# Second cross attention in the forms of the first: float32 scores over 64 rows, half-row transposes, inverse sums read by ScalarE

### Which function is being tuned?

```python
def _layernorm(z): ...            # over the last axis
def rmsnorm(x, w): return x * rsqrt(mean(x * x) + 1e-6) * w

def L0_xattn(ctx, latent):        # ctx (2, 1024, 256), latent (2, 64, 256)
    # 16 query heads, 4 key heads, 64 wide; q and k go through rmsnorm
    attn = softmax(einsum('bkgqd,bksd->bkgqs', q, k)); out = einsum('bkgqs,bksd->bkgqd', attn, v)
    return out @ wo.T

def L1_xattn(q, k, v):            # q (2, 64, 256), k = v = ctx; 16 heads, 16 wide
    def proj(x, W, bias):
        y = einsum('bsd,ed->bse', x, W) + bias
        return y.reshape(b, -1, 16, 16).transpose(0, 2, 1, 3)
    qh, kh, vh = proj(q, Wq, bq), proj(k, Wk, bk), proj(v, Wv, bv)
    scores = einsum('bhqd,bhkd->bhqk', qh, kh) / sqrt(16)
    attn = softmax(scores)
    x = einsum('bhqk,bhkd->bhqd', attn, vh)
    return x.transpose(0, 2, 1, 3).reshape(b, -1, 256) @ Wo.T + bo

x = x + L0_xattn(ctx, _layernorm(x))
x = x + L0_attn(_layernorm(x))        # a scan over the tokens and a feed-forward of 512
x = x + L0_ffn(_layernorm(x))         # 8 experts of 128, top 2
x = x + L1_xattn(_layernorm(x), ctx, ctx)
x = x + L1_attn(_layernorm(x))        # attention among the 64 tokens
x = x + L1_ffn(_layernorm(x))         # 16 experts and a shared one of 128, top 2
```

### Which lines change?

Keys of the second attention are kept as one float32 copy (`kT1`), written by ScalarE alone; all low-part instructions of VectorE go away. The key weights carry 64 columns twice, so that every second 512 keys come out with their two halves of 64 rows exchanged. A tile's two halves of 512 keys can then be multiplied from different halves of the rows, in plain float32, with four heads on 64 rows and zeros in the rows of the other heads (`qT1`); the four masks of the query are written by ScalarE and VectorE, two each. The transposes of the probabilities go by halves of 64 rows, as in the first attention. In both attentions ScalarE reads the spread inverse sums, which VectorE read before.

```diff
@@ -34,8 +34,9 @@
 H0, HK0, D0 = 16, 4, 64
 G0 = H0 // HK0
 H1, D1 = 16, 16
-GRP1 = P // (2 * D1)
 TILES = B * H0 // 2
+K1W = KT * 3 * 64
+KV1W = K1W + D
 FF = 512
 E0, F0 = 8, 128
 E1, F1 = 16, 128
@@ -46,9 +47,9 @@
 ROWS = [("inw", D), ("ffw", D), ("rb", E0),
         ("bo1", D), ("abo", D), ("gb", E1)]
 COLS = [("alog", KT), ("cout", KT), ("dskip", KT), ("b1", E0), ("abq", KT), ("abk", KT), ("abv", KT),
-        ("bk1", KT), ("bv1", KT), ("bq1", H1 * D1 // 64),
+        ("bk1", KT), ("bk1s", KT), ("bv1", KT), ("bq1", 2 * KT),
         ("qnw", 1), ("knw", 1)]
-CONSTS = [("ident", P), ("headmask", GRP1), ("pairmask", 2 * D1), ("theta0", P), ("iota", E1)]
+CONSTS = [("ident", P), ("headmask", 64 // D1), ("pairmask", 2 * D1), ("theta0", P), ("iota", E1)]
 
 
 
@@ -114,16 +116,17 @@
 
         wo0 = new("wo0", [P, 8, D])
         r_k = region(4 * 4 * B * S)
-        kstack = place("kstack", [P, 4, B * S], F32R, r_k)
-
         kT0 = place("kT0", [P, 2, B * S], F32, r_k)
         wdn = place("wdn", [P, E1 + 1, D], F32, r_k)
+
+        kT1 = place("kT1", [P, KT, B * S], F32, r_k)
+        qT1 = place("qT1", [P, B, 4, 64 // D1, T], F32, r_k + 4 * KT * B * S)
         vals = new("vals", [P, NCTX, D])
         r_pt = region(4 * 4 * NKEY * 256)
         pt = place("pt", [P, 4, NKEY, 256], F32, r_pt)
 
         ctx_raw = place("ctx_raw", [P, 4, KT, CHUNK], F32, r_pt)
-        wkv_raw = [place(f"wkv_raw{l}", [P, KT, 512], F32, r_pt + 4 * 4 * KT * CHUNK + l * 4 * KT * 512)
+        wkv_raw = [place(f"wkv_raw{l}", [P, KT, (512, KV1W)[l]], F32, r_pt + 4 * 4 * KT * CHUNK + l * 4 * KT * 512)
                    for l in range(2)]
 
         w1 = place("w1", [P, KT, E0 * F0], F32, r_pt)
@@ -394,18 +389,18 @@
 
             def k1_mm(n):
 
-                ft, keys, bank = k1_piece(n)
+                ft, keys, bank, swap = k1_piece(n)
                 if n == 0:
                     pe.wait_ge(sem("wkv_split1"), 2)
                 if n >= 2:
-                    pe.wait_ge(sem("klo1"), 2 * (n - 1))
+                    pe.wait_ge(sem("kT1"), n - 1)
                 else:
                     pe.wait_ge(sem("pv_read0"), 4)
-                fs = slice(ft * P, (ft + 1) * P)
                 parts = [(wkv_hi[1], ctx_hi), (wkv_lo[1], ctx_hi), (wkv_hi[1], ctx_lo)]
                 for m, (w, x) in enumerate(parts):
                     for k in range(KT):
-                        mm = pe.matmul(bank[:], w[:, k, fs], x[:, k, keys],
+                        at = (3 * ft + swap) * 64
+                        mm = pe.matmul(bank[:], w[:, k, at:at + P], x[:, k, keys],
                                        start=(m == 0 and k == 0), stop=(m == 2 and k == KT - 1))
                 mm.then_inc(sem("k1_mm"), 1)
 
@@ -483,58 +478,44 @@
                                    start=True, stop=True)
                 mm.then_inc(sem("score0"), 1)
 
-            def score(l, i):
-
-                if l == 0:
-                    return score0(i)
+            def score1(i):
+
                 b, r = divmod(i, TILES // B)
                 if i % 8 == 0:
-                    pe.wait_ge(sem("klo1"), i + 8)
+                    pe.wait_ge(sem("kT1"), i // 2 + 4)
                 if i < 2:
-                    pe.wait_ge(sem("q1_lo"), 2 * i + 2)
+                    pe.wait_ge(sem("qT1_act"), i + 1)
+                    pe.wait_ge(sem("qT1_dve"), i + 1)
                 if i >= 2:
-                    pe.wait_ge(sem(f"exp{l}"), i - 1)
-                h = 2 * r
-                grp = h // 4
-                for part in range(2):
-                    for c in range(S // 512):
-                        mm = pe.matmul(scores(l, i)[:, c * 512:(c + 1) * 512],
-                                       qstack[part][:, b, h:h + 2, :],
-                                       kstack[:, grp, b * S + c * 512:b * S + (c + 1) * 512],
-                                       start=(part == 0), stop=(part == 1))
-                mm.then_inc(sem(f"score{l}"), 1)
-
-            def p_turn0(i):
-
-                pe.wait_ge(sem("exp0"), i + 1)
+                    pe.wait_ge(sem("exp1"), i - 1)
+                ft, j = divmod(r, 4)
+                for c in range(S // 512):
+                    at = 64 * ((j // 2 + c) % 2)
+                    mm = pe.matmul(scores(1, i)[:, c * 512:(c + 1) * 512],
+                                   qT1[at:at + 64, b, KT * c + ft, 2 * (j % 2):2 * (j % 2) + 2],
+                                   kT1[at:at + 64, ft, b * S + c * 512:b * S + (c + 1) * 512],
+                                   start=True, stop=True)
+                mm.then_inc(sem("score1"), 1)
+
+            def score(l, i):
+
+                return (score0, score1)[l](i)
+
+            def p_turn(l, i):
+
+                pe.wait_ge(sem(f"exp{l}"), i + 1)
                 if i == 0:
-                    pe.wait_ge(sem("kn0"), NCTX)
+                    pe.wait_ge(sem(("kn0", "v1")[l]), NCTX)
                 else:
-                    pe.wait_ge(sem("pt_even0"), i)
-                    pe.wait_ge(sem("pt_odd0"), i)
+                    pe.wait_ge(sem(f"pt_even{l}"), i)
+                    pe.wait_ge(sem(f"pt_odd{l}"), i)
                 for kt in range(NKEY):
                     for x in range(2):
                         at = slice(64 * x, 64 * x + 64)
                         mm = pe.transpose(tr_ps[x][:, kt * T:(kt + 1) * T],
                                           prob[at, i % 3, kt * P:(kt + 1) * P], ident[at, at])
                         if kt == NKEY - 1:
-                            mm.then_inc(sem("p_turn0"), 1)
-
-            def p_turn(l, i):
-
-                if l == 0:
-                    return p_turn0(i)
-                pe.wait_ge(sem(f"exp{l}"), i + 1)
-                for hf in range(2):
-                    if i >= 1:
-                        pe.wait_ge(sem(f"pt_{('even', 'odd')[hf]}{l}"), i)
-                    else:
-                        pe.wait_ge(sem(("kn0", "v1")[l]), NCTX)
-                    for j in range(4):
-                        kt = 4 * hf + j
-                        mm = pe.transpose(tr_ps[hf][:, j * P:(j + 1) * P],
-                                          prob[:, i % 3, kt * P:(kt + 1) * P], ident)
-                    mm.then_inc(sem(f"p_turn{l}"), 1)
+                            mm.then_inc(sem(f"p_turn{l}"), 1)
 
             def inv_spread(l, g):
 
@@ -805,16 +786,12 @@
                                turn_bank(p)[:, :].rearrange("p (f k) -> p f k", f=2),
                                ACT.Copy).then_inc(sem("kT0"), 1)
 
-            def k1_hi(n):
-
-
-                ft, keys, bank = k1_piece(n)
+            def k1_keep(n):
+
+                ft, keys, bank, swap = k1_piece(n)
                 act.wait_ge(sem("k1_mm"), n + 1)
-                for half in range(2):
-                    rows_ = slice(64 * half, 64 * half + 64)
-                    act.activation(kstack[rows_, 2 * ft + half, keys], bank[rows_, :], ACT.Identity,
-                                   bias=cols[rows_, COL_AT["bk1"][0] + ft:COL_AT["bk1"][0] + ft + 1]
-                                   ).then_inc(sem("khi1"), 1)
+                act.activation(kT1[:, ft, keys], bank[:], ACT.Identity,
+                               bias=col(("bk1", "bk1s")[swap], ft)).then_inc(sem("kT1"), 1)
 
             def v1_copy(*tiles):
 
@@ -852,12 +829,24 @@
                     act.wait_ge(sem("wkv_split1"), 2)
                 if i >= 8 and i % 4 == 0:
                     act.wait_ge(sem(f"pv{l}"), i // 4 - 1)
-                act.activation(pt_half(l, i, 0), tr_ps[0][:].rearrange("p (k q) -> p k q", k=(NKEY, 4)[l]),
+                act.activation(pt_half(i, 0), tr_ps[0][:].rearrange("p (k q) -> p k q", k=NKEY),
                                ACT.Copy).then_inc(sem(f"pt_even{l}"), 1)
 
+            def inv_read(l, g):
+
+                act.wait_ge(sem("inv_spread%d" % l if g == 3 else "pv%d" % l), g + 1)
+                if g >= 1:
+                    act.wait_ge(sem(f"pv_read{l}"), g)
+                n = (D, P)[l]
+                act.activation(inv_all[:, 0:n], inv_bank(g)[:, 0:n], ACT.Copy).then_inc(sem("inv_all"), 1)
+
             def attention(l):
-                for i in range(TILES + 2):
-                    if i >= 2:
+                for i in range(TILES + 4):
+                    if i >= 10 and i % 4 == 2:
+                        inv_read(l, (i - 10) // 4)
+                    if i == TILES + 3:
+                        inv_read(l, 3)
+                    if 2 <= i < TILES + 2:
                         pt_even(l, i - 2)
                     if i < TILES:
                         exp(l, i)
@@ -899,18 +888,18 @@
             attention(0)
 
             v1_copy(0, 1)
-            k1_hi(0)
-            k1_hi(1)
+            k1_keep(0)
+            k1_keep(1)
             v1_copy(2, 3, 4, 5, 6)
-            k1_hi(2)
+            k1_keep(2)
             v1_copy(7)
...
@@ -921,20 +910,20 @@
                 act.activation(wide[:, e * P:(e + 1) * P],
```

(112 more changed lines are left out.)

### What did one profiled run look like?

One profiled execution on the slowest core, in us unless ns is written; L12 is line 12 of the kernel. 1 busy time (PEld: TensorE's weight loads), 2 busy tenths in 40 slices (PEclk: granted clock), 3 DMA queues, 4 the chain that ended last, 5 costly groups with the idle time before them and its releaser, 6 DMA issues.

```text
span 222.8 us, 4195 instructions
## 1 busy us (share of the span) xinstructions
PE 200.8 (90%) x1610; PEld 153.7 (69%) x1610; DVE 150.0 (67%) x316; ACT 115.0 (52%) x229; POOL 30.8 (14%) x39
## 2 busy tenths in 40 slices
PE   0899999799999989999999989999999874889993
PEld 0576888345565657888788967877777763679992
DVE  2464684588686863388589889977876543476774
ACT  3563757789676650265571878967676022012210
POOL 1249995600000000100000000000000000000000
PEclk9999999999999999999999999999999997699999
DMA  6996000000000001930000006970006400000000
GB/s 194 386 404 256 0 3 3 0 0 3 0 3 3 0 3 18 393 157 0 1 0 3 1 0 206 445 337 6 0 3 216 187 0 1 0 0 3 0 3 24
DMA packets 4034, 18.17 MB, mean 82 GB/s; under 512 B 808, under 2 KB 1712, under 8 KB 2992
## 3 DMA queue, kind: packets, MB, share of 16 engines
q1 hardware_dynamic: 4016, 17.91, 21.0%
HBM read 17.78 MB, written 0.13 MB: 80 GB/s over the span
## 4 chain that ended last, share of the span: by engine, by line
PE 77%; DVE 11%; ACT 6%; issue 3%; DMA 2%; POOL 0%; SPq 0%; DVEq 0%
PE bank L390 11%; PE wide L607 7%; PE wide L501 7%; PE bank L535 7%; PE wide L480 6%; PE bank L607 6%; PE bank L569 6%; PE bank L576 3%; PE bank L518 3%; PE bank L784 3%; PE bank L408 2%; DVE nmx L1049 2%; PE bank L425 2%; PE bank L602 2%; DMA wkv_raw<-in_wkv 2%
## 5 line engine op out<-in xcount | busy, mean ns | idle before, releaser
L1049 DVE TENSOR_REDUCE nmx<-wide 128x1 f32<-128x1024 f32 x32 | 39.2, 1224 | 12.4 <-PE wide L480 6.9
L845 ACT ACTIVATE prob<-wide,nmx 128x1024 f32<-128x1024 f32 x32 | 35.7, 1116 | 6.4 <-DVE nmx L1049 6.1
L855 ACT ACTIVATE pt<-bank 128x512 f32<-128x512 f32 x32 | 19.1, 597 | 15.6 <-PE bank L518 8.6
L324 POOL TENSOR_TENSOR sm<-sm,half 128x1 f32<-128x1 f32 x8 | 4.4, 554 | 146.8 <-DVE sm L982 140.5
L1076 DVE COPY pt<-bank 128x512 f32<-128x512 f32 x32 | 21.8, 682 | 3.6 <-PE bank L518 1.9
L480 PE MATMUL wide<-kT,qT 64*128 64x512 f32 x64 | 18.1, 641 | 1.4 <-ACT prob L845 0.8
L607 PEld LDWEIGHTS bank<-zT,wgu 128*128 128x128 f32 x136 | 17.5, 192 | 2.0 <-issue 1.4
L607 PE MATMUL bank<-zT,wgu 128*128 128x128 f32 x136 | 18.0, 276 | 0.8 <-DVE hid L1324 0.7
L390 PE MATMUL bank<-wkv_hi,ctx_hi 128*128 128x512 f32 x32 | 12.3, 468 | 6.6 <-ACT ctx_hi L872 6.6
L518 PEld LDWEIGHTS bank<-consts,prob 64*128 64x128 f32 x256 | 10.3, 138 | 10.3 <-issue 10.3
L535 PE MATMUL bank<-consts,prob 128*128 128x128 f32 x128 | 16.9, 274 | 0.5 <-ACT vals L825 0.5
(11 more groups left out here) (197 smaller groups left out, 386.6 us busy)
## 6 DMA issues: line engine op xcount, KB each, us to landing
wgu<-in_wgu SPq DMA_DIRECT2D x1, 2304.0 KB, 15.8
wdn<-in_wdn SPq DMA_DIRECT2D x1, 2176.0 KB, 7.8
w<-in_w SPq DMA_DIRECT2D x2, 1024.0 KB, 7.5
wgu<-in_wgu SPq DMA_DIRECT2D x1, 2048.0 KB, 9.3
ctx_raw<-in_ctxT SPq DMA_DIRECT2D x3, 512.0 KB, 8.9
wkv_raw<-in_wkv SPq DMA_DIRECT2D x2, 512.0 KB, 6.5
wq<-in_wq SPq DMA_DIRECT2D x1, 1024.0 KB, 8.0
wo<-in_wo SPq DMA_DIRECT2D x1, 1024.0 KB, 12.3
```

The costliest lines, as they stand in the source:

```text
L845: act.activation(prob[:, i % 3], scores(l, i)[:], ACT.Exp, bias=nmx[:, l, i:i + 1], accum_out=sums[:, l, i:i + 1]).then_inc(sem(f"exp{l}"), 1)
L855: act.activation(pt_half(l, i, 0), tr_ps[0][:].rearrange("p (k q) -> p k q", k=(NKEY, 4)[l]), ACT.Copy).then_inc(sem(f"pt_even{l}"), 1)
L1049: dve.tensor_reduce(nmx[:, l, i:i + 1], scores(l, i)[:], AX.X, ALU.max, negate=True).then_inc(sem(f"nmx{l}"), 1)
```

### How fast was the old version?

| what | value |
|---|---|
| time, median of 3 runs | 224.08 us (222.10 to 224.38) |
| profiled execution: time, span | 224.75 us, 222.8 us |
| busy, share of the span | TensorE 90%, VectorE 67%, ScalarE 52%, GpSimd 14% |
| granted TensorE clock | 1.00 from 0 to 180 us and from 200 us on, 0.83 from 180 to 200 us |
| first attention, scores (L480) | start at 40.8 us, the last at 77.3 us |
| between the attentions | 88 to 131 us |
| second attention, scores (L501) | start at 131.1 us, the last at 167.8 us |
| VectorE copy of one half of a tile (L1076) | x32, mean 0.682 us |
| ScalarE exponential (L845), copy (L855) | x32 each, mean 1.116 us and 0.597 us |
| query for the second attention, on the chain: sum with bias (L1268), high part (L934), two low parts (L1274) | 0.70, 0.73 and 1.43 us |
| VectorE low part of the keys (L1042) | x16, mean 0.750 us |
| inverse sums of a group, VectorE: reciprocal (L1058), spread (L1063) | 0.18 and 0.30 us |
| chain from 88 to 182 us | L501 16.5%, L535 15.6%, L607 10.4%, L576 8.1%, L1042 3.3%, L815 2.9% |

### What was expected?

The prediction took TensorE as the pace of the second attention, with VectorE close behind. Savings of 3 + 0.3 + 1.8 + 1.0 + 1.2 = 7.3 us off 224.1 gave about 217.0 us, range 214.0 to 220.5.

### Faster or slower?

Faster: a run takes 3.2% less time than it did.

| | before | changed |
|---|---|---|
| time, median (before: the three runs named above and a fourth) | 223.09 us (221.56 to 224.38, 4 runs) | 215.46 us (215.41 to 216.45, 4 runs) |
| ratio to before | | 0.9675, 95% interval 0.9622 to 0.9727 |
| profiled execution: time, span | 224.75 us, 222.8 us | 215.41 us, 213.5 us |
| TensorE, VectorE, ScalarE busy | 200.8, 150.0, 115.0 us | 191.2, 133.0, 111.2 us |

The profiled execution of the kernel before had TensorE at its lower clock for some 7 us near the end and the changed one had not; that makes the spans differ by 9.3 us where the medians differ by 7.6.

A forecast was written before the change was run, and what follows sets the result against it.

The forecast's parts named there:

- TensorE's share of a tile in the second attention: Steady tiles of the second attention: TensorE work falls from 2.59 to 2.12 us, or from 2.64 to 2.2 us with spreading.
- mutual waiting: Second attention's tiles: VectorE, at 2.2 to 2.3 us, and TensorE wait for each other, so 2.35 us a tile.
- start and drain: Start and end of the second attention: 1.2 us saved.
- The early tiles: First five tiles of the second attention, without value products: already near VectorE's pace, so they save 0.3 us.
- the ten tiles that were to save 3 us: Ten tiles of the second attention, at an estimated 2.35 us a tile, save 3 us.
- Between the attentions: VectorE's 0.76 us low-part instructions disappear, several on the chain between 95 and 111 us; 1.8 us kept.
- The query masks: Before the second attention: one step replaces a high and two low ones; TensorE has 2.1 us meanwhile, so 1.0 us gained.
- The inverse reads on ScalarE: Both attentions: the reads moved from VectorE hide in ScalarE's idle time.
- The way to the other side: TensorE waits for VectorE every tile, its clock falls to 1.2 GHz, adding 10 us: 227 us; slower by over 1%: 0.03.

### Why was the prediction right: the steps, one by one?

The prediction was 217.0 us (214.0 to 220.5); the kernel took 215.46 us, 7.6 us less than before, against a sum of 7.3 us. By stages the profiled executions give 2.6 us between the attentions and 3.8 us in the second one. Those are the stages that the sum was made of, so it was 0.9 us too high. The rest of the 7.6 us was not forecast, and that the two numbers lie so close is luck. One part is 0.45 us at the front, ahead of the first attention, whose cause is open. The other, as far as the runs show it, is TensorE's clock behind the second attention: ten further executions of the kernel before with a mean clock of 0.999 or more had a median of 222.1 us, and the changed kernel's three like that took 215.4, 215.4 and 216.5 us, so 6.7 us less at the middle one. Inside the sum two terms were mis-sized in opposite directions.

**The main cause, as forecast: TensorE's share of a tile in the second attention.** TensorE set the pace of the steady tiles before and still does. A steady tile took 2.64 us before and 2.24 us after, and the attention from its first score to its output projection 44.8 and 41.0 us, 3.8 us less. Neither part of the change brings that alone. With half-row transposes put into the kernel before, the tile took 2.40 us, the attention 43.0 us, and the time fell by 0.4%; with the new scores and whole-row transposes it took 2.71 us, the attention 46.0 us, and the time fell by 0.5%. The forecast had 2.12 us for the new work of a tile. It took the costs from the first attention (0.96 us to the start of the transposes, 0.59 us to the value products), where both forms stand side by side; that is why the 2.12 us came out (1.06 + 0.49 + 0.57 in a tile that nothing held up), with the parts cut differently. Taking each part by itself would have failed: whole-row transposes took 0.87 us behind full-row scores and 1.02 us behind 64-row scores.

**What makes the half-row form cheap** is that the two halves of the rows are issued in turn, so that they can run at the same time. With the sixteen transposes in another order, first all of one half of the rows and then all of the other, they took 0.80 us a tile and not 0.49 to 0.67, nearly the 0.87 us of the old form, and the time rose from 215.5 to 219.2 us. The Trainium skill, page "TensorEngine Tiling (Array Packing)", section "Key Properties", says that different tiles of the array can load weights and multiply in parallel; the run agrees. In this kernel each half of the rows also writes a bank of its own, so the order alternates banks as well, and no run separates the two. The plain float32 scores by themselves bring almost nothing: four instructions of 512 columns in the trace either way, 1.15 us before and 1.06 us after.

**The step that failed inside the tile: mutual waiting.** The forecast raised 2.2 us to 2.35 us a tile because VectorE would be close behind. Measured was 2.24 us. VectorE waited for the scores 6 times between 142 and 160 us, 2.2 us in all, as this answer on its waits shows (what waited, for what, us in total, times, longest):

```profile
DVE nmx L1024 <- PE wide L494: 2.2, 6, 0.6
```

With VectorE's maximum taken over half of each row and so shortened by 0.54 us a tile, the tile went to 2.18 us. So VectorE costs 0.06 us a steady tile, not 0.15. That the two score buffers and three probability buffers let VectorE's longer tiles, those with inverses and output, even out is a reading of the program that no run tests.

**The step that failed outside it: start and drain.** The forecast gave them 1.2 us. From the first score to the first transposes it took 5.45 us before and 5.36 us after; from the last spreading of inverse sums to the output projection 2.17 and 2.18 us. That chain is a maximum, two exponentials and two value copies at the start, and inverses, spreading and 1.75 us of value products at the end; the change touches none of them. The early tiles gained more than forecast, 0.6 us where 0.3 was expected. Of the ten tiles that were to save 3 us, eight saved 3.2 us, and the last two nothing: from the end of those eight to the last spreading of inverse sums it took 6.58 us before and 6.64 us after, because there TensorE now waits for VectorE's maximum and copies. The shorter maximum of the run above took 1.6 us off the start, the early tiles and the end together, and 0.5 us off the eight steady tiles: VectorE is a limit of the changed attention at its two ends. In all, the forecast gave the second attention 4.5 us, and it gained 3.8.

**Between the attentions** the forecast kept 1.8 us of the time freed and found TensorE busy for the rest. It was 1.6 us (from the first output projection to the end of the query product 40.36 us before, 38.72 us after). The chain of the changed kernel (start us, duration us, what) has nothing of VectorE where low parts had stood:

```profile
95.00 0.35 PE wide L446 x2
95.35 2.16 PE bank L420 x18
97.52 0.27 PE wide L446 x2
97.79 1.44 PE bank L420 x12
99.23 1.40 PE bank L403 x6
```

With the low-part work put back on VectorE, the stretch from the first output projection to the second attention grew by 0.9 us, from 40.8 to 41.7 us. The other 0.7 us of the 1.6 is not tested by a run of its own; what else changed in that stretch is that ScalarE writes each piece of keys in one instruction of 0.69 us and not in two of 0.68 us, which had stood on the chain as pairs at 94 and 108 us.

**The query masks** were to gain 1.0 us, limited by keys and values that TensorE has to do meanwhile. From the end of the query product to the first score it took 3.08 us before and 2.10 us after, and those 2.10 us are that work, in the chain of the changed kernel; no run changed the masks alone:

```profile
125.89 1.38 PE bank L403 x6
127.27 0.72 PE bank L420 x6
127.99 1.08 PE wide L494 x4
```

**The inverse reads on ScalarE** were to be free. The first attention, from its first score to its output projection, has kept its 46.8 us, and with the reads back on VectorE the second took 0.4 us more, so their move is worth a little there and costs nothing in the other.

**The way to the other side** was a clock that falls because TensorE waits for VectorE in every tile. It did not: the clock stayed at 1.00 through the attention, and in the steady tiles TensorE ran without gaps. The clock falls later, behind the second attention, and it did so in the profiled execution of the kernel before: 0.50 and 0.56 from 188 to 194 us, behind a stretch, 184 to 188 us, in which TensorE had been busy for 1.33 of 4 us. The profiled execution of the changed kernel kept 1.00 there, though TensorE had been busy for just 1.43 us from 178 to 182 us, and was 2.5 us shorter over unchanged work. That is part of the 9.3 us between the two spans, and no result of the new attention. In the other six kernels, too, the profiled execution shows a drop behind the second attention, three of them with the changed scores and transposes left as they are. The mean clock of each execution says the same: the kernel before had 0.985 or 0.992 in nine of nineteen, the changed kernel 0.992 in one of four and 0.999 or 1.000 in the rest, and five of the six variants never had more than 0.992. So a drop comes with and without the change, and what decides it stays open.

### What carries over to other kernels?

Price a form of instruction together with its neighbours on TensorE: with half-row transposes and 64-row scores together the attention became 3.8 us shorter, with the transposes alone 1.7 us shorter, with the scores and their companions but without the transposes 1.2 us longer. Where another stage of the same kernel already has the combination, take the interval from start to start there and not the mean durations. When two instructions on different halves of the rows are meant to overlap, alternate them in the program's order; the other order made this kernel 3.75 us slower, about half of the whole gain.

### What did the runs show of the hardware beyond that?

- A whole-row weight load went 0.40 us ahead of the end of full-row matmuls and only 0.07 us ahead of the end of 64-row matmuls, and the eight transposes behind took 0.87 us in the first case and 1.02 us in the second.
- Sixteen 64x64 transposes took 0.49 us when nothing was waited for and the halves alternated, 0.80 us with the halves in sequence, with a mean duration of one of 0.22 us in either order: the mean of one instruction says nothing on overlap.
- A drop of the granted clock to 0.50 for some microseconds went with 0.9 to 2.4 us more in a part of the kernel that no version changed, in the kernel before mostly in ten filler instructions that the next transposes wait behind: 4.47 us at the lower clock, 2.32 us at the higher. It is as large as several of the terms discussed here; compare stages, not spans.
